# A step's convolution and second in_proj ahead of the experts' first product, and output pieces in the step's first quarter

**Profiler page.** The page is one execution under the profiler, slowest core; times in us unless marked ns, Lnnn a source line. Parts: engine busy times, 40 slices in busy tenths (PEclk is TensorE's granted clock), DMA queues, the critical chain, the costliest instruction groups (busy, mean ns, idle before and its releaser), DMA issues.

```text
span 2688.6 us, 35562 instructions; the slowest of 8 cores (2631.0 to 2688.6 us)
## 1 busy us (share of the span) xinstructions
PE 1774.5 (66%) x10204; PEld 927.6 (35%) x10204; DVE 2090.8 (78%) x1738; ACT 1549.1 (58%) x2353; POOL 1223.1 (45%) x899
## 2 busy tenths in 40 slices
PE   2636454555666677767767787678868886647766
PEld 1323222222333333333333444334434443414444
DVE  5518998978998899988998887678868877676741
ACT  2335463553765678767786666566747767444410
POOL 1023553545345466635533455265545645134361
PEclk9877676777888889978898889788988888868888
DMA  9796686787423644564455465866767658453455
GB/s 278 244 257 199 206 242 193 201 256 237 144 106 117 201 142 142 146 189 147 140 177 177 132 215 186 235 194 204 225 206 236 220 191 260 139 166 94 129 161 149
DMA packets 237799, 502.99 MB, mean 187 GB/s; under 512 B 22832, under 2 KB 130395, under 8 KB 220460
## 3 DMA queue, kind: packets, MB, share of 16 engines
q1 hardware_dynamic: 186076, 282.48, 33.5%
q0 software_dynamic: 50528, 217.91, 27.9%
q10 hardware_dynamic: 1008, 0.34, 0.1%
HBM read 388.77 MB, written 112.49 MB: 186 GB/s over the span
## 4 chain that ended last, share of the span: by engine, by line
PE 30%; DVE 21%; ACT 21%; issue 15%; DMA 10%; SPq 1%; POOL 1%; DVEq 1%; ACTq 1%; POOLq 0%
DVE P L1166 11%; PE PA L602 10%; PE B L602 9%; PE PB L602 9%; ACT dA L924 6%; DMA Cb<-d_bc 2%; ACT L978 2%; DMA wo<-d_wout 2%; ACT L1036 2%; DVE P L1174 2%; ACT xst L1027 2%; ACT yo L1065 1%; ACT L924 1%; ACT zt L978 1%; DMA ov_a<-x 1%
## 5 line engine op out<-in xcount | busy, mean ns | idle before, releaser
L1166 DVE TENSOR_TENSOR_SCAN P<-dA,P 128x2057 bf16<-128x2057 f32 x256 | 1146.0, 4477 | 50.7 <-ACT dA L924 50.1
L924 ACT ACTIVATE dA<-delta,A_neg 128x512 f32<-128x512 f32 x1024 | 653.3, 713 | 14.4 <-DVE P L1166 13.6
L602 PE MATMUL B<-P,ident 128*128 128x512 bf16 x1024 | 309.8, 431 | 136.4 <-DVE P L1174 135.3
L1545 POOL COPY cz<-P 128x8 bf16<-128x8 bf16 x112 | 121.4, 1084 | 602.8 <-DVE P L1166 602.7
L1523 POOL DMA_INDIRECT w<-d_w,widx x92 | 322.2, 3502 | 159.0 <-PE PB L602 83.4
L1155 DVE TENSOR_TENSOR P<-u,Bb 128x2048 bf16<-128x2048 bf16 x256 | 318.5, 1244 | 34.1 <-DMA Bb<-d_bc 34.1
L1174 DVE TENSOR_TENSOR P<-P,Cb 128x2048 bf16<-128x2048 bf16 x256 | 314.5, 1228 | 13.1 <-DMA Cb<-d_bc 13.0
L955 ACT ACTIVATE xzh<-B 128x512 bf16<-128x512 f32 x128 | 75.5, 589 | 410.8 <-PE B L602 410.8
L602 PE MATMUL B<-xnt,win 128*128 128x512 bf16 x960 | 273.6, 435 | 16.9 <-ACT xpr L993 12.9
L1182 DVE SCALAR_TENSOR_TENSOR delta<-B,dtb,spl 128x512 f32<-128x512 f32 x64 | 48.0, 750 | 216.2 <-ACT spl L942 214.8
L602 PEld LDWEIGHTS B<-P,ident 128*128 128x128 bf16 x1024 | 101.9, 107 | 281.1 <-issue 213.7
(11 more groups left out here) (222 smaller groups left out, 3121.6 us busy)
## 6 DMA issues: line engine op xcount, KB each, us to landing
wo<-d_wout SPq DMA_DIRECT2D x33, 1024.0 KB, 6.8
wo<-w_w POOLq DMA_DIRECT2D x64, 512.0 KB, 7.6
win<-d_win SPq DMA_DIRECT2D x120, 256.0 KB, 5.3
d_ys<-yo SPq DMA_DIRECT2D x92, 256.0 KB, 6.4
d_w<-ys POOLq DMA_DIRECT2D x64, 256.0 KB, 6.6
Bb<-d_bc SPq DMA_DIRECT2D x32, 512.0 KB, 9.3
Cb<-d_bc SPq DMA_DIRECT2D x32, 512.0 KB, 15.8
ov_c<-d_yz SPq DMA_DIRECT2D x32, 512.0 KB, 5.4
```

Of the source, the lines that this page charges most:

```text
L602: return pe.matmul(out, lhsT, rhs, start=first, stop=end, skip_group_check=True)
L924: op = act.activation(sb["dA"][:, (Q % 3) * QW + n * SEG + 2:(Q % 3) * QW + (n + 1) * SEG], sb["delta"][:, (s % 2) * T:(s % 2 + 1) * T], A ...
L1166: dve.tensor_tensor_scan(P, sb["dA"][:, (Q % 3) * QW:(Q % 3) * QW + QN], P, 0.0, ALU.mult, ALU.add).then_inc(*up("sc", Q))
L1545: gp.tensor_copy(view(sb["cz"], Q % 32 * 10 + 1, [[10, 2], [2, 4]]), view(sb["P"], (Q % 4) * QW + SEG, [[QW, 2], [SEG, 4]])).then_inc(*up( ...
```

**Old kernel.**

| what | value |
|---|---|
| median of 3 runs | 2686.44 us |
| the profiled execution's own time | 2690.13 us |
| its span (core 4, the slowest; the others 2631.0 to 2667.1) | 2688.6 us |
| busy: TensorE / VectorE / ScalarE / GpSimd | 1774.5 / 2090.8 / 1549.1 / 1223.1 us |
| busy from 1100 to 1400 us: TensorE / VectorE / ScalarE | 217.90 / 267.17 / 221.71 us |
| busy from 1700 to 2000 us: TensorE / VectorE / ScalarE | 226.50 / 219.64 / 184.27 us |
| chain that ended last, share of the span: TensorE / VectorE / ScalarE / issue / DMA | 30% / 21% / 21% / 15% / 10% |
| granted TensorE clock, core 4 | 0.838 |

**Computes.**

```python
xn = layernorm(x)
xz = einsum('bld,ed->ble', xn, in_proj_w)              # in_proj, 2048 columns
x_, z = split(swapaxes(xz, 1, 2), 2, axis=1)
x_, z = silu(dwconv(x_, conv_x_w)), silu(dwconv(z, conv_z_w))   # 4 taps
dtr, Bm, Cm = split(einsum('bdl,ed->ble', x_, x_proj_w), ...)
delta = softplus(dtr @ dt_proj_w.T + dt_proj_b)
# for every time step, 1024 channels x 16 states:
#   h = exp(delta * A) * h + (delta * x_) * B ;  y = sum(h * C) + D * x_
s = einsum('bld,ed->ble', concat([y, z]), out_proj_w)  # out projection
# ffn(xn): sigmoid gate, top 2 of 8 experts, plus a shared expert
#   expert e: gelu(xn @ W1[e] + b1[e]) @ W2[e] + b2[e]
g = silu(sum(gate_e * expert_e) + shared)
out = x + s * g
```

**Change tried.** In the second quarter of a step the convolution of the first in_proj tile, the second in_proj and the second layernorm transpose are issued on TensorE ahead of the experts' first product. For the first eight groups of output rows, both "g" pieces and the second "s" piece move from the second quarter of their steps to the first.

```diff
     if p_ < 8:
         a_ = 33 + 3 * p_
-        places = ((a_ - 1, 3), (a_, 1), (a_ + 1, 1), (a_ + 1, 3), (a_ + 2, 1), (a_ + 2, 3), (a_ + 3, 3))
+        places = ((a_ - 1, 3), (a_, 0), (a_ + 1, 0), (a_ + 1, 3), (a_ + 2, 0), (a_ + 2, 3), (a_ + 3, 3))
     else:
...
                 elif w == 1:
                     if r is not None:
                         pe_ln_transpose(pe, 2 * r)
+                    if jobs:
+                        pe_conv(pe, jobs[0])
+                        pe_in_proj(pe, jobs[1])
+                    if r is not None:
+                        pe_ln_transpose(pe, 2 * r + 1)
                     if m is not None:
                         pe_w1(pe, m)
-                    if jobs:
-                        pe_conv(pe, jobs[0])
-                    if r is not None:
-                        pe_ln_transpose(pe, 2 * r + 1)
-                    if jobs:
-                        pe_in_proj(pe, jobs[1])
```

**Forecast.** In steps with post-processing the loop between TensorE and ScalarE, not VectorE, was taken to set the pace. Gains of 34 + 10 less 12 lost gave 32 us net, so 2654 us, range 2618 to 2692.

**Outcome.** Run time went up by 3.1%.

After the change the kernel takes 2768.91 us, the median of 4 runs (2766.2 to 2777.87), against 2687.22 us before (4 runs). The ratio is 1.0311, 95% interval 1.0284 to 1.0338. Executions in which the cores of one die ran at a lower clock, and longer, than the others are left out of all ratios.

What follows compares the result with a forecast made beforehand.

Steps and rivals of the forecast that it cites:

- The step that failed: Steps with post-processing, 33 to 58: moving the gate-weighted rows into TensorE's wait for ScalarE takes up to 2.1 us off each.
- one condition for this gain: Gate-weighted rows in their new quarter: up to 2.1 us leaves a step's path only if the gathered rows have landed.
- The 2.14 us of the gate-weighted rows: Path from second transposed block to gelu: the rows take 2.14 us of it, of which 1.3 was counted as won.
- The second slice of the out projection: Moved eight times: TensorE waits over 4 us for its weights; transposes and delta come some 7 us later, mostly absorbed.
- a cost of 12 us in eight steps: Second out projection slice: the product on TensorE's path ends about 1.5 us later, eight times, 12 us lost.
- The way to the other side: Delayed transposes and delta not absorbed: eight steps lose 7 us each, 56 against gains of 44; about 2698 us (slower: 0.18).
- The 0.8 us of a step: Steps with post-processing: with the second in_proj first, ScalarE's copy of it runs under the experts' product, saving about 0.8 us.
- 10 us for the plain expert steps: Earlier expert steps, near VectorE's own time: a gain of 10 us together.
- 34 us: Gain in 16 steps with post-processing between step 33 and 58, at 2.1 us each (0.8 order, 1.3 gate-weighted rows).

**Why the prediction was wrong.**

The prediction was 2654 us, faster, in a range of 2618 to 2692; the kernel became 3.1% slower, 2768.91 us.

**The main cause is the place of the moved pieces at the head of the step on TensorE.** With the pieces' new places alone, and the old order, the kernel was slower by a ratio of 1.0282; with the whole change by 1.0311; and with the whole change but the same pieces issued later in the same quarter, behind the transposes of the expert rows, by 1.0071. In the steps with pieces (from the 31st to the 60th) the time of the median core went from 1027.5 to 1103.7 us, and back to 1028.6 us with the pieces behind.

The step that failed: "the gate-weighted rows move to the quarter in which TensorE waits for ScalarE, so up to 2.1 us more leaves it". TensorE does wait there, but for ScalarE's answer to its own transposes. Work put behind the transposes can fill that wait; work put ahead of them moves it. In the step that was followed in the trace (step 52, with a second "g" piece) the transposes came 6.89 us later. ScalarE, which had waited 1.3 us in the whole execution before its copy of the expert rows, waited 98.5 us on the slowest core. Behind that copy stand the softplus and the delta, which came 5.46 us later in that step (12.79 in place of 7.33 us behind the last product of the step before). (The Trainium skill, "PSUM — Partial Sum Buffer", section "Engine vs sequencer instructions", says that matmuls start and complete in program order; the trace agrees, as the transposes stood behind a piece that was idle for 3.03 us.)

The prediction made one condition for this gain, that the gathered rows had landed. The first "g" piece of a group mostly met it: 48 of 64 did not wait at all, the mean wait was 0.37 us, and its eight steps still lost 18.5 us (313.7 to 332.2). So the place failed and not the condition. The second "g" met a wait that the prediction did not look for: 50 of 64 waited for the PSUM pair into which they write. The "s" piece at the end of the step before holds it until VectorE has multiplied it out, in the first quarter of the next step. Its mean wait was 3.04 us, and its steps lost 33 us (265.8 to 298.8). The pieces also ran longer (3.13 us in place of 2.21 for the first "g", 3.35 in place of 2.31 for the second), in the step followed at a granted clock of 0.50. No run divides the loss between wait and length.

**The gain was also mis-sized.** The 2.14 us of the gate-weighted rows were counted as on the path, 1.3 of them as won. In the very step from which they were read, the timeline before the change shows ScalarE at work beside them:

```profile
1655.40 0.39 PE L602 MATMUL PB<-b2x,oh 11*128 11x512 bf16 x1
...
1656.20 1.02 ACT L1027 ACTIVATE xst<-B 128x1024 bf16<-128x1024 bf16 x1
...
1657.54 0.28 PE L602 MATMUL PA<-ones,b1t 3*128 3x256 bf16 x1
```

The experts' product (the last line) needs the copy of the second transposed block (the middle line), which ended at 1657.22 us, 0.32 us before the product began. So in this step the product could have begun at most 0.32 us earlier without the piece. Over the 14 steps that have both such a piece and such a copy, on all eight cores, this lead was 0.32 us in the median, and under 0.5 us in 84 of 112 cases. The piece had mostly been hidden there already. This fits the runs: with the pieces behind the transposes the steps with pieces took 1028.6 us against 1027.5 before.

**The second slice of the out projection.** The mechanism was named: the piece stands in front of the transposes and delays them and the delta. TensorE was to stand for over 4 us, and it stood for 4.61 us in the mean: 30 of 64 waits ended with the landing of the weights, as predicted, 34 with the PSUM pair. (From the prediction's own figures the transposes come 8.1 us later, 1737.6 + 3.66 - 1733.17, not "some 7".) What was wrong is the overlap: VectorE's wait was to absorb most of the delay, at a cost of 12 us in eight steps, a figure for which no row was given. These steps lost 44 us (271.5 to 315.6). The way to the other side that was named, 2698 us if nothing is absorbed, had the right mechanism, but for 8 of the 24 moved pieces.

**The layernorm steps.** The prediction took the diff's new place of the second layernorm transpose for free and did not mention it. The steps that carry these transposes lie in the stretch from the 1st to the 13th delta, which went from 597.5 to 631.5 us. The experts' product used to run ahead of that transpose, which waits some 9 us for ScalarE's copy of the first one, and now stood behind it, where it also took 7.17 us in place of 4.83 (medians). With that transpose alone put back behind the product, the stretch took 589.8 us, and the kernel's ratio fell from 1.0311 to 1.0218.

**The other gains.** The 0.8 us of a step for a copy that runs under the product, and 10 us for the plain expert steps, are not shown. In the plain expert steps the kernels with the new order took 539.4 to 545.4 us and those with the old order 547.5 and 559.8, so a small gain is likely there. In the steps with pieces, where 34 us were to come from the order and the "g" pieces together, the new order alone brought 1022.3 us against 1027.5, with overlapping cores.

The stretches add up on the median core: -5.4 + 34.0 - 2.1 + 76.2 - 2.5 = 100.2 us, and the median of the spans rose by 99.0 us. The metric rose by 82 us; in the profiled executions the slowest core before had 29 us of its own in the plain expert steps, and 12 after.

**What to carry to other kernels.**

Idle time of an engine in a stretch can be filled only behind the instruction whose answer it is waiting for; work put in front of it moves the whole exchange, even when that work itself need not wait. Before moving work to the head of a quarter, look up which buffer it will draw and when its last reader is done, and not only whether its inputs are there. Before counting work on a chain as time to be won, look whether another engine ends its part just as late: here ScalarE's copy ended 0.32 us before the product that seemed to wait for the piece. And where two works change places, ask what each of them used to hide: the product was hidden in the time until ScalarE's copy only as long as it stood ahead of the transpose that waits for this copy.

**What was not expected of the hardware.**

Gelu's table load did not use the idle time ahead of it. With the new order ScalarE has nothing to do before the gelu and waits for the experts' product, 4.13 us in the step followed; the load of 1.28 us still comes after the wait (139.8 us in 32 waits on one pair and 124.1 us in 30 on the other), so it is added to the path behind the product. Before, it followed ScalarE's copies of the second in_proj at once, and its idle time was 5.1 us in all. In the step followed the gelu's load began 0.13 us after the product ended (2219.48), and the gelu itself at 2220.90 us. In the program the waits of the gelu stand ahead of the instruction that brings the load; no run put the load ahead of them.
